# First group of layer 0 normalised and quantized in the key-value stage; its transposed rows kept in device memory and read back

## The chip, the cores and the metric

The kernel is one launch on one core of a Trainium2 chip, written by hand for its five engines: TensorE (PE, with its weight loads PEld), VectorE (DVE), ScalarE (ACT), GpSimd (POOL) and SyncE (SP), which only issues transfers. Each engine runs its own list of instructions in order and waits on semaphores for the others. The metric is the device time of one execution in microseconds (us), the median of several runs.

## The reference

Two layers run one after the other on x of shape (2, 2048, 256), all float32. Layer 0, to which the change belongs:

```python
xn = _layernorm(x, axis=-1)
# attention branch (linear attention), on xn
q, k, v = jnp.split(jnp.einsum('bsd,de->bse', xn, Wqkv) + bqkv, 3, axis=-1)
qp, kp = jax.nn.elu(q) + 1.0, jax.nn.elu(k) + 1.0
kv = jnp.einsum('bsd,bse->bde', kp, v)                 # one sum over all 2048 rows
num = jnp.einsum('bsd,bde->bse', qp, kv)
den = jnp.einsum('bsd,bd->bs', qp, jnp.sum(kp, axis=1))[..., None]
x1 = layer_norm(xn + num / (den + ATTN_EPS), g1, b1)
attn = layer_norm(x1 + (silu(x1 @ Wg + bg) * (x1 @ Wu + bu)) @ Wd + bd, g2, b2)
# feed-forward branch in blockwise fp4 (16 values to a scale), on the same xn
gate, y = fp4_linear(xn, w_gate), fp4_linear(xn, w_up)
ffn = fp4_linear(silu(gate) * y, w_down)
x = x + attn + ffn
```

Layer 1 (softmax attention with 16 heads, and a routed feed-forward) takes x from there and is not touched.

## The kernel before, in words

The 4096 rows are 32 tiles (NT) of 128 rows, in 8 groups (NG) of four. Five stages follow each other, each in a block of its own with a barrier at its end: `phase_kv` and `phase_mix` (layer 0), then `phase_project`, `phase_shift` with `phase_attend`, and `phase_finish` (layer 1).

`phase_kv` (L114 to L424) makes the sum kv, which needs every row, and prepares weights meanwhile. It is a software pipeline of 44 steps, written out by hand: in step s tile s gets its statistics on DVE (L362), tile s-4 is normalised (L375), s-5 is transposed on PE (L246), s-6 is copied from PSUM to SBUF by ACT (`copy_turn`, L302, ring of four tiles `a_xT`), s-7 is projected to key and value (L253), s-8 gets the key's bias on DVE (L382) and its value kept by ACT (`keep_v`, L307), s-9 goes through exp and relu on ACT (L312, L313), s-10 is finished on DVE (L387), and s-11 is summed into kv on PE (L263). In twelve steps DVE also rounds a piece of the fp4 weights (two parts: scales L54 to L60, grid L71 to L83), and in 23 steps PE and ACT transpose a piece of the weights (L271). After tile 15, the first batch's sum is read out of PSUM by DVE (`keep_sums(0)`, L393 and L396), and PE may start the second batch's sum only after that (`sums_kept`, L398). SP loads x and the weights (L206, L201, L209).

`phase_mix` (L469 on) does all the rest of layer 0, a group at a time. The order of its pieces is the table `MIX_HEAD` (the first group's head), a loop over seven turns `MIX_TURN` (the body of group i, then the tail of group i woven with the head of group i+1) and `MIX_LAST`. The pieces: TX transposes the four normalised tiles to `m_xT` (PE L521, copy on ACT L609), Q is the query projection from `m_xT` (L534; its exp and relu on ACT L644 and L645), XQ transposes a quantized tile (L540), F is the fp4 gate and up product (L548), N the attention numerator (L557), HT and FD the transpose of the quantized hidden row (L566) and its down product (L572), TY and G and D the other feed-forward (L528, L586, L592). On DVE `norm_x` (L731) normalises a group, `round_x` (two halves, L54 to L83) quantizes it to `m_xq`, `round_h` quantizes the hidden row, and `attend` reads the same `m_xn` (L779). In the first group all of this starts after the barrier between the two stages. A float32 matmul is two passes on PE, so that one piece Q (two products of 128x512) is four matmul rows in the trace and two in a list of instructions.

Of the kernel before, what the change touches and what calls it, by code (L numbers as in the profile page):

```python
# [112 lines left out]
TURN_FIRST = 14  # L113


def phase_kv(nc, w, T, NT):
# [5 lines left out]
    with ExitStack() as c:  # L122
# [7 lines left out]
        xn, xT = sb("xn", [P, 2 * G, C]), sb("xT", [P, G, CC, P])  # L130
# [66 lines left out]
        def _(sp):  # L197
# [7 lines left out]
            def load_x(g):  # L205
                sp.dma_start(T["x"][:, g * G:(g + 1) * G, :], x_in[g * G:(g + 1) * G, :, :].rearrange("n p c -> p n c")).then_inc(x_loaded[g], 16)  # L206
# [31 lines left out]
            sp.wait_ge(loaded, 16 * (9 + len(T["rows"]) - 1))  # L238

        @blk.tensor  # L240
        def _(pe):
# [110 lines left out]
        def _(dve):  # L352
# [46 lines left out]

            def round_weights(n, part):  # L400
# [7 lines left out]
            for step in range(NT + KV_LAST_LAG):  # L408
                if 0 <= step - 8 < NT:
# [5 lines left out]
                if step - 12 == PER_BATCH - 1:  # L415
                    keep_sums(0)
# [1656 lines left out]
```

## Time and profile before

| what | value |
|---|---|
| median of 3 runs | 2117.89 us (2117.14, 2117.89, 2124.28) |
| the profiled execution | 2123.53 us, its span 2121.8 us |
| mean granted TensorE clock | 0.976 of full |
| PE busy | 1977.0 us (93%) |
| ACT busy | 1399.5 us (66%) |
| DVE busy | 934.9 us (44%) |
| POOL busy | 289.2 us (14%) |
| from the first instruction to the end of `phase_kv` | 0 to about 134 us |
| `phase_mix` | about 134 to 790 us |
| one turn of the loop of `phase_mix` | 79.3 us |

The busy shares are means over stages that have little in common: ACT's 66% is the softmax of layer 1, after 790 us, and is 27 us in a turn of 79 us in `phase_mix`. What bounds the two stages touched has to be read from windows of the trace and from what each engine waited for.

### The profile page before, as it was taken

How to read it: one execution, taken by the hardware profiler on the slowest of the kernel's cores; microseconds unless marked ns; L12 is line 12 of the kernel's file. 1: busy time of each engine (PE TensorE's matmuls, PEld its weight loads, DVE VectorE, ACT ScalarE, POOL GpSimd, SP SyncE). 2: the span in 40 equal slices, each digit the busy share in tenths (PEclk: the TensorE clock that was granted, in tenths of full speed). 3: DMA queues.
4: the chain of work that ended last, by engine and by line, in shares of the span. 5: the costliest groups of instructions: out<-in, count | busy, mean ns of one | idle time of the engine just before them, and what ended most of it. 6: DMA issues, size and time to landing. Idle time of an engine off the chain costs nothing. (4 is left out here: it accounts for less than half of the span.)

```text
span 2121.8 us, 31684 instructions
## 1 busy us (share of the span) xinstructions
PE 1977.0 (93%) x10095; PEld 846.8 (40%) x10095; DVE 934.9 (44%) x2376; ACT 1399.5 (66%) x1944; POOL 289.2 (14%) x321
## 2 busy tenths in 40 slices
PE   6889999999999977886999999999999999999998
PEld 3545665665665644553222222222222222222237
DVE  7857878878878857785123330230000000000003
ACT  2433333333333313777899999999999999999962
POOL 1002303303303313555000000001000000000000
PEclk9999999999999998898999999999999999999999
DMA  9000000000000001234100100101101101101005
GB/s 276 1 1 1 1 0 0 0 0 0 0 0 0 0 1 38 100 125 157 34 25 22 31 22 25 31 16 51 31 15 30 30 15 30 30 15 30 16 0 169
DMA packets 60362, 72.58 MB, mean 34 GB/s; under 512 B 13422, under 2 KB 51864, under 8 KB 60280
## 3 DMA queue, kind: packets, MB, share of 16 engines
q1 hardware_dynamic: 55608, 69.93, 10.9%
q0 software_dynamic: 576, 1.57, 0.2%
q10 hardware_dynamic: 4096, 0.02, 0.2%
q8 instruction: 47, 0.77, 0.2%
q14 instruction: 35, 0.29, 0.0%
HBM read 45.40 MB, written 26.08 MB: 34 GB/s over the span
## 5 line engine op out<-in xcount | busy, mean ns | idle before, releaser
L1500 ACT ACTIVATE s_e<-s_sc 128x1024 f32<-128x1024 f32 (+1 forms) x1056 | 979.9, 1003 | 46.9 <-PE s_sc L1531 39.6
L1544 PE MATMUL s_ob<-s_e,s_v 128*32 128x512 f32 x4096 | 546.9, 606 | 0.1
L1655 DVE COPY s_o<-s_ob 128x512 f32<-128x512 f32 x32 | 22.1, 692 | 665.6 <-PE s_ob L1544 665.6
L1531 PE MATMUL s_sc<-t_q,t_k 99*128 99x512 bf16 x1024 | 270.7, 384 | 13.1 <-DMA t_q<-softmax_shift 11.2
L1531 PE MATMUL s_sc<-s_q,s_k 99*128 99x512 bf16 x1024 | 271.0, 381 | 0.0
L1531 PEld LDWEIGHTS s_sc<-t_q,t_k 99*128 99x128 bf16 x1024 | 80.0, 98 | 263.2 <-ACT s_e L1500 188.6
L1531 PEld LDWEIGHTS s_sc<-s_q,s_k 99*128 99x128 bf16 x1024 | 78.4, 97 | 258.4 <-ACT s_e L1500 202.9
L1544 PEld LDWEIGHTS s_ob<-s_e,s_v 128*32 128x32 f32 x4096 | 80.7, 108 | 218.4 <-ACT s_e L1500 130.7
L662 ACT ACTIVATE m_th<-m_mm,t_bg 128x512 f32<-128x512 f32 (+1 forms) x48 | 33.0, 687 | 129.2 <-PE m_mm L586 125.6
L652 ACT ACTIVATE m_tf<-m_mm 128x352 f32<-128x352 f32 x64 | 29.7, 463 | 128.1 <-PE m_mm L548 128.0
L572 PE MATMUL m_out<-t_wdq,m_hqT 128*128 128x256 f32 (+1 forms) x384 | 94.4, 387 | 1.2 <-ACT m_hqT L609 1.2
L592 PE MATMUL m_out<-t_wd,m_hT 128*128 128x256 f32 (+1 forms) x384 | 94.5, 388 | 0.0
L548 PE MATMUL m_mm<-t_wgq,m_xqT 128*128 128x352 f32 x256 | 90.3, 475 | 3.9 <-DVEq L781 3.9
L548 PE MATMUL m_mm<-t_wuq,m_xqT 128*128 128x352 f32 x256 | 86.2, 459 | 0.0
L572 PEld LDWEIGHTS m_out<-t_wdq,m_hqT 128*128 128x128 f32 (+1 forms) x384 | 69.6, 189 | 23.8 <-issue 12.1
L592 PEld LDWEIGHTS m_out<-t_wd,m_hT 128*128 128x128 f32 (+1 forms) x384 | 69.3, 189 | 23.8 <-issue 15.3
L756 DVE TENSOR_TENSOR m_hf<-m_tf,m_uf 128x352 f32<-128x352 f32 x64 | 44.4, 703 | 73.3 <-ACT m_uf L653 70.2
L586 PE MATMUL m_mm<-m_x1T,t_wg 128*128 128x512 f32 x160 | 76.0, 597 | 0.0
L586 PE MATMUL m_mm<-m_x1T,t_wu 128*128 128x512 f32 x160 | 75.2, 592 | 0.0
L609 ACT COPY m_hqT<-m_tp 128x512 f32<-128x512 f32 x64 | 24.3, 435 | 74.3 <-PE m_tp L566 74.1
L1906 POOL DMA_INDIRECT x_rows<-o_routed,t_slot_row x4 | 4.1, 1018 | 470.7 <-DVE o_routed L1974 470.7
L1006 PE MATMUL p_qk<-t_wqkv,p_xT 128*128 128x512 f32 x128 | 68.0, 658 | 0.0
(305 smaller groups left out, 2596.3 us busy)
## 6 DMA issues: line engine op xcount, KB each, us to landing
qk_parts<-p_partsT SPq DMA_DIRECT2D x48, 256.0 KB, 3.1
t_q<-qk_parts SPq DMA_DIRECT2D x96, 64.0 KB
t_k<-qk_parts SPq DMA_DIRECT2D x96, 64.0 KB
s_q<-qk_parts SPq DMA_DIRECT2D x96, 64.0 KB
s_k<-qk_parts SPq DMA_DIRECT2D x96, 64.0 KB
t_x<-in_L_attn_x SPq DMA_DIRECT2D x8, 512.0 KB, 9.4
xn_rows<-p_xn SPq DMA_DIRECT2D x8, 512.0 KB, 3.8
x_rows<-t_x SPq DMA_DIRECT2D x8, 512.0 KB, 2.9
```

Source lines behind the costliest of these rows:

```text
L548: last = pe.matmul(b[j][:, 0:HALF], xqT[:, t % 2, ch, :], wt[:, ch, half * HALF:(half + 1) * HALF], start=ch == 0, stop=ch == CC - 1)
L572: last = pe.matmul(b[:, 0:C], hqT[0:rows, m, :], T["wdq"][0:rows, m, :], start=m == 0, stop=m == len(FB) - 1)
L586: last = pe.matmul(b[j][0:rows, :], wt[:, ch, r0:r0 + rows], x1T[:, ch, :], start=ch == 0, stop=ch == CC - 1)
L592: last = pe.matmul(b[:, 0:C], hT[0:rows, m, n * P:(n + 1) * P], T["wd"][0:rows, m, :], start=m == 0, stop=m == len(GB) - 1)
L609: return act.copy(dst, tp[n % 2][0:rows, 0:k, :])
L652: act.activation(tf[:, half, :], pair[pk][0][:, 0:HALF], ACT.Silu)
L662: act.activation(th[0:rows, n % 2, :], pair[pk][0][0:rows, :], ACT.Silu, bias=T["bg"][0:rows, n:n + 1])
L756: dve.tensor_tensor(hf[:, half * HALF:(half + 1) * HALF], tf[:, half, :], uf[:, half, :], ALU.mult).then_inc(S["f_gated"].sem, 1)
L1006: last = pe.matmul(qkb[t % 2][:, :], xT[:, t % G, ch, :], T["wqkv1"][:, ch, 0:2 * C], start=ch == 0, stop=ch == CC - 1)
L1500: act.activation(ex_of(s)[:, 0:n], sc[s % BANKS_][:, 0:n], ACT.Exp, scale=D ** -0.5).then_inc(S["exp_done"].sem, 1)
L1531: last = pe.matmul(sc[s % BANKS_][:, j * 512:(j + 1) * 512], ks[h][:, kt * P:(kt + 1) * P], qs[h][:, qc * 512:(qc + 1) * 512], start=True, ...
L1544: last = pe.matmul(ob[h][32 * qc:32 * qc + 32, :], vh[h][:, kt, :], ex_of(s)[:, j * 512:(j + 1) * 512], start=kt == 0, stop=kt == KT - 1)
```

## The change

Four things change.

1. `phase_kv` gets two buffers of four tiles each for the transposed rows instead of a ring of four tiles. When a group's four tiles are in one, ACT issues a transfer from its own queue: group 0 goes to an SBUF tile `first_xT`, groups 1 to 7 go to a new array `xT_rows` in device memory, 512 KB each. ACT reuses a buffer only after its transfer has landed.
2. In steps 30 to 37 of `phase_kv` DVE also normalises the four tiles of group 0 again (into `first_xn`) and quantizes them (into `first_xq`), so that `phase_mix` begins with both there.
3. In `phase_mix` the piece TX is gone in all eight groups. SP reads a group's transposed rows back from `xT_rows` as soon as the Q pieces of the group before are done. In the loop, Q 0 of the next group moves up to the place where TX stood, ahead of FD 3.
4. In `phase_kv`, PE's `sums` goes from the front of a step to its end, and DVE's `keep_sums(0)` to the front of its step. The semaphores of the loads of x are four instead of eight, each used twice.

```diff
+FIRST_STEP = 30
-        xn, xT = sb("xn", [P, 2 * G, C]), sb("xT", [P, G, CC, P])
+        xn, xT = sb("xn", [P, 2 * G, C]), sb("xT", [P, 2, CC, N4])
             def load_x(g):
+                after(sp, x_loaded[g % 4], g // 4 * 16)
...
             for step in range(NT + KV_LAST_LAG):
-                if 0 <= step - 11 < NT:
-                    sums(step - 11)
                 if 0 <= step - 5 < NT:
                     turn(step - 5)
...
                     project(step - 7)
+                if 0 <= step - 11 < NT:
+                    sums(step - 11)
...
             def copy_turn(t):
                 act.wait_ge(turned, t + 1)
-                after(act, kv_ready, t - G + 1)
-                act.copy(xT[:, t % G, :, :], tp[t % 2][:, :, :]).then_inc(xT_copied, 1)
+                g = t // G
+                after(act, kv_ready, t - 2 * G + 1)
+                if g >= 2 and t % G == 0:
+                    act.wait_ge(xT_out[g % 2], g // 2 * 16)
+                act.copy(xT[:, g % 2, :, t % G * P:(t % G + 1) * P], tp[t % 2][:, :, :]).then_inc(xT_copied, 1)
+
+            def store_turned(g):
+                act.wait_ge(xT_copied, G * (g + 1))
+                if g:
+                    act.dma_start(T["xT_rows"][g, :, :], xT[:, g % 2, :, :].rearrange("p c n -> p (c n)")).then_inc(xT_out[g % 2], 16)
+                else:
+                    act.dma_start(T["first_xT"][:, :, :], xT[:, 0, :, :]).then_inc(xT_out[0], 16)
...
                     keep_v(step - 8)
+                if 0 <= step - 9 < NT and (step - 9) % G == 0:
+                    store_turned((step - 9) // G)
                 if 0 <= step - 9 < NT:
                     exp(step - 9)
...
+            def normalise_first(t):
+                dve.tensor_scalar(T["first_xn"][:, t, :], T["x"][:, t, :], T["mv"][:, t, 0:1], T["rstd"][:, t:t + 1], ALU.subtract, ALU.mult).then_inc(o.sem, o.one())
+            def round_first(half, part):
+                rows = T["first_xn"][:, 2 * half:2 * half + 2, :].rearrange("p t c -> p (t c)")
+                to = T["first_xq"][:, 2 * half:2 * half + 2, :].rearrange("p t c -> p (t c)")
+                if part == 0:
+                    fp4_scales(o, dve, rows, P, 2 * C // BLOCK, amax, scale, inv)
+                else:
+                    fp4_grid(o, dve, rows, to, P, 2 * C // BLOCK, scale, inv, qy, qm).then_inc(o.sem, o.one())
...
+                if FIRST_STEP <= step < FIRST_STEP + G:
+                    normalise_first(step - FIRST_STEP)
+                if 0 <= step - FIRST_STEP - G < 4:
+                    half, part = (step - FIRST_STEP - G) // 2, (step - FIRST_STEP - G) % 2
+                    round_first(half, part)
...
-MIX_HEAD = [("TX", 0), ("TX", 1), ("XQ", 0), ("Q", 0), ("Q", 1), ("F", 0), ("F", 1), ("XQ", 1), ("N", 0), ("N", 1), ("HT", 0)]
+MIX_HEAD = [("XQ", 0), ("Q", 0), ("Q", 1), ("F", 0), ("F", 1), ("XQ", 1), ("N", 0), ("N", 1), ("HT", 0)]
-    ("TX", 0, 1), ("TX", 1, 1), ("FD", 3, 0), ("XQ", 0, 1), ("Q", 0, 1), ("Q", 1, 1), ("D", 0, 0), ("F", 0, 1), ("D", 1, 0), ("F", 1, 1), ("XQ", 1, 1),
+    ("Q", 0, 1), ("FD", 3, 0), ("XQ", 0, 1), ("Q", 1, 1), ("D", 0, 0), ("F", 0, 1), ("D", 1, 0), ("F", 1, 1), ("XQ", 1, 1),
...
-        xn, xT = sb("xn", [P, GROUP, C]), sb("xT", [P, CC, N4])
+        xn, xT, xq = T["first_xn"], T["first_xT"], T["first_xq"]
+        @blk.sync
+        def _(sp):
+            for i in range(1, NG):
+                sp.wait_ge(S["pair_ready"].sem, S["pair_ready"].now(i - 1, PAIR_USE["Q", 1] + 1))
+                if i > 1:
+                    sp.wait_ge(xT_loaded, (i - 1) * 16)
+                sp.dma_start(xT[:, :, :].rearrange("p c n -> p (c n)"), T["xT_rows"][i, :, :]).then_inc(xT_loaded, 16)
...
                 elif kind == "Q":
                     b = pair_for(i, kind, n)
+                    if ahead:
+                        pe.wait_ge(xT_loaded, i * 16)
                     for ch in range(CC):
-                        copied(i, "TX", ch)
...
-            norm_x(0, 0)
-            round_x(0, 0)
-            round_x(0, 1)
+            dve.sem_inc(S["xn_ready"].sem, GROUP)
+            dve.sem_inc(S["xq_ready"].sem, 2)
```

PE's list in the loop, from the transposes of the last hidden row (HT 3, `m_hq`) to the first D. Before (TX is `m_xn`, Q is `m_xT`, FD 3 is `m_hqT`, XQ 0 is `m_xq`, D 0 is `m_hT`):

```order
L566 MATMUL m_tp<-t_ident,m_hq 64x128
...
L521 MATMUL m_tp<-t_ident,m_xn 128x128
L509 REGISTER_ALU
L521 MATMUL m_tp<-t_ident,m_xn 128x128 x4
L572 MATMUL m_out<-t_wdq,m_hqT 128x256 x6
...
L540 MATMUL m_tp<-t_ident,m_xq 128x128 x2
...
L534 MATMUL m_mm<-m_xT,t_wqkv 128x512 x3
L589 ISA
L592 MATMUL m_out<-t_wd,m_hT 128x256 x6
```

And in the changed kernel:

```order
L602 MATMUL m_tp<-t_ident,m_hq 64x128
L540 ISA
L568 REGISTER_ALU
L570 MATMUL m_mm<-t_first_xT,t_wqkv 128x512 x2
...
L608 MATMUL m_out<-t_wdq,m_hqT 128x256 x2
L573 ISA
L576 MATMUL m_tp<-t_ident,t_first_xq 128x128 x2
L570 MATMUL m_mm<-t_first_xT,t_wqkv 128x512 x2
L625 ISA
L628 MATMUL m_out<-t_wd,m_hT 128x256 x6
```

The eight transposes are gone, and of the four products of Q two now stand ahead of FD 3 and two behind XQ 0.

DVE's list in `phase_kv` around the read-out of the first batch's sum (`t_kv`), before:

```order
L382 TENSOR_TENSOR a_kb<-a_mm,t_bkv 128x256
L387 SCALAR_TENSOR_TENSOR a_kp<-a_ek,a_rk 128x256
L375 TENSOR_SCALAR a_xn<-t_x,t_mv,t_rstd 128x256
L393 COPY t_kv<-a_acc 128x1 x2
L396 SCALAR_TENSOR_TENSOR t_kv<-t_bkv,t_kv,a_acc 128x256 x2
```

and in the changed kernel:

```order
L410 COPY t_kv<-a_acc 128x1 x2
L413 SCALAR_TENSOR_TENSOR t_kv<-t_bkv,t_kv,a_acc 128x256 x2
L399 TENSOR_TENSOR a_kb<-a_mm,t_bkv 128x256
L404 SCALAR_TENSOR_TENSOR a_kp<-a_ek,a_rk 128x256
L392 TENSOR_SCALAR a_xn<-t_x,t_mv,t_rstd 128x256
```

The read-out moved up over three instructions.

DVE's list at the end of `phase_kv` in the changed kernel, where steps 37 to 39 stand (before there are only the rows `a_kb` and `a_kp`):

```order
L399 TENSOR_TENSOR a_kb<-a_mm,t_bkv 128x256
L404 SCALAR_TENSOR_TENSOR a_kp<-a_ek,a_rk 128x256
L71 TENSOR_TENSOR a_qy<-t_first_xn,a_inv 128x512
L73 TENSOR_SCALAR a_qm<-a_qy 128x512
L75 TENSOR_SCALAR a_qm<-a_qm 128x512
L77 TENSOR_TENSOR a_qy<-a_qy,a_qm 128x512
L79 TENSOR_TENSOR a_qy<-a_qy,a_qm 128x512
L83 TENSOR_TENSOR t_first_xq<-a_qy,a_scale 128x512
L399 TENSOR_TENSOR a_kb<-a_mm,t_bkv 128x256
L404 SCALAR_TENSOR_TENSOR a_kp<-a_ek,a_rk 128x256
L399 TENSOR_TENSOR a_kb<-a_mm,t_bkv 128x256
L404 SCALAR_TENSOR_TENSOR a_kp<-a_ek,a_rk 128x256 x3
```

The last grid part of the new rounding stands between the key biases of tiles 29 and 30.

## Rows read from the trace of the kernel before

**Rows 1.** Busy time of each engine by stretch; the third is one turn.

```profile
core 0: us, PE busy (x) PEld busy (x) DVE busy (x) ACT busy (x) POOL busy (x), PEclk, DMA share, GB/s
30.00:93.00 63.00, 54.03 (x203) 32.67 (x202) 59.14 (x182) 26.95 (x82) 6.11 (x5) 0.96 0.33 93
93.00:132.40 39.40, 39.38 (x155) 24.66 (x153) 18.43 (x54) 19.17 (x56) 1.01 (x1) 1.00 0.00 1
...
212.32:291.64 79.32, 74.99 (x276) 46.58 (x277) 63.88 (x126) 26.36 (x56) 20.40 (x22) 1.00 0.00 0
```

**Rows 2.** PE's waits in one turn (290 to 370): total, times, longest.

```profile
PE m_tp L521 <- ACT m_hqT L609: 1.1, 1, 1.1
...
PE m_tp L540 <- DVE m_xq L83: 0.4, 1, 0.4
```

**Rows 3.** Timeline around TX and Q in one turn: start, length, engine.

```profile
289.64 0.87 PE L566 MATMUL m_tp<-t_ident,m_hq 128*128 128x128 f32 x6
...
291.64 1.11 PE L521 MATMUL m_tp<-t_ident,m_xn 128*128 128x128 f32 x8 [1.13 <-ACT m_hqT L609]
...
292.59 2.95 PE L572 MATMUL m_out<-t_wdq,m_hqT 128*128 128x256 f32 x12
...
295.07 0.69 DVE L83 TENSOR_TENSOR m_xq<-m_qy,m_xscale 128x512 f32<-128x512 f32 x1
...
295.90 0.43 PE L540 MATMUL m_tp<-t_ident,m_xq 128*128 128x128 f32 x2 [0.36 <-DVE m_xq L83]
...
296.17 3.63 PE L534 MATMUL m_mm<-m_xT,t_wqkv 128*128 128x512 f32 x8
...
299.63 2.95 PE L592 MATMUL m_out<-t_wd,m_hT 128*128 128x256 f32 x12
```

**Rows 4.** Timeline of `phase_kv` around the read-out of the first sum.

```profile
89.30 1.39 PE L263 MATMUL a_acc<-a_vb,a_kp 128*128 128x257 f32 x4 [4.41 <-DVEq L398]
...
94.49 0.42 DVE L382 TENSOR_TENSOR a_kb<-a_mm,t_bkv 128x256 f32<-128x256 f32 x1 [1.34 <-PE a_mm L253]
...
98.47 0.38 PE L246 MATMUL a_tp<-t_ident,a_xn 128*128 128x128 f32 x2
```

**Rows 5.** Timeline from the end of `phase_kv` into `phase_mix`.

```profile
128.26 4.17 PE L263 MATMUL a_acc<-a_vb,a_kp 128*128 128x257 f32 x16
128.46 0.42 DVE L382 TENSOR_TENSOR a_kb<-a_mm,t_bkv 128x256 f32<-128x256 f32 x1 [1.83 <-PE a_mm L253]
...
135.52 1.38 DVE L731 TENSOR_SCALAR m_xn<-t_x,t_mv,t_rstd 128x256 f32<-128x256 f32 x4 [1.92 <-issue]
...
136.81 0.68 DVE L54 TENSOR_REDUCE m_xamax<-m_xn 128x32 f32<-128x512 f32 x1
...
142.06 0.68 DVE L54 TENSOR_REDUCE m_xamax<-m_xn 128x32 f32<-128x512 f32 x1
...
142.20 0.69 PE L540 MATMUL m_tp<-t_ident,m_xq 128*128 128x128 f32 x2 [4.47 <-DVE m_xq L83]
...
142.68 6.25 PE L534 MATMUL m_mm<-m_xT,t_wqkv 128*128 128x512 f32 x8
...
148.76 1.35 PE L548 MATMUL m_mm<-t_wgq,m_xqT 128*128 128x352 f32 x4
```

**Rows 6.** Two stretches at the lower clock; the columns are those of Rows 1.

```profile
28.50:31.90 3.40, 3.40 (x6) 1.34 (x5) 3.19 (x15) 1.25 (x4) 0.44 (x1) 0.51 1.07 372
...
142.20:148.70 6.50, 6.50 (x10) 2.96 (x11) 5.57 (x11) 1.64 (x3) 0.00 (x0) 0.55 0.00 1
```

**Rows 7.** SP's issues of loads of x, and landing times of 512 KB transfers.

```profile
0.80 0.46 SPq L206 DMA_DIRECT2D t_x<-in_L_attn_x  x1
...
13.85 4.61 SPq L206 DMA_DIRECT2D t_x<-in_L_attn_x  x1
...
t_x<-in_L_attn_x SPq DMA_DIRECT2D x8, 512.0 KB, 9.4
```

**Rows 8.** The exp of tile 0 on ACT, and DVE's reader of it.

```profile
22.30 0.42 ACT L312 ACTIVATE a_ek<-a_kb 128x256 f32<-128x256 f32 x1
...
26.73 0.41 DVE L387 SCALAR_TENSOR_TENSOR a_kp<-a_ek,a_rk 128x256 f32<-128x256 f32 x1
```

More of the change, by code:

```diff
@@ L139, in phase_kv @@
             "var_ready", "pow_ready", "xn_ready", "turned", "xT_copied", "kv_ready", "k_biased", "v_kept", "k_exp", "kp_ready", "kv_summed", "sums_kept"))
-        x_loaded = [sem(f"x_loaded{g}") for g in range(NG)]
+        x_loaded = [sem(f"x_loaded{g}") for g in range(4)]
         wkv_loaded, gate_loaded, up_loaded, down_loaded, bias_loaded, turn_loaded, col_loaded, loaded = (sem(n) for n in (
             "wkv_loaded", "gate_loaded", "up_loaded", "down_loaded", "bias_loaded", "turn_loaded", "col_loaded", "loaded"))
+        xT_out = [sem(f"xT_out{k}") for k in range(2)]
         rounded, weight_turned, weight_copied, dve_order, const_set, ident_zero, ident_set = (sem(n) for n in (
@@ L238, in _ @@
             sp.wait_ge(loaded, 16 * (9 + len(T["rows"]) - 1))
+            for k in range(2):
+                sp.wait_ge(xT_out[k], NG // 2 * 16)
         @blk.tensor
@@ L252, in project @@
                 for ch in range(CC):
-                    last = pe.matmul(mm[t % 2][:, :], xT[:, t % G, ch, :], T["wqkv"][:, ch, C:3 * C], start=ch == 0, stop=ch == CC - 1)
+                    last = pe.matmul(mm[t % 2][:, :], xT[:, t // G % 2, ch, t % G * P:(t % G + 1) * P], T["wqkv"][:, ch, C:3 * C], start=ch == 0, stop=ch == CC - 1)
                 last.then_inc(kv_ready, 1)
@@ L359, in stats @@
                 if t % G == 0:
-                    dve.wait_ge(x_loaded[t // G], 16)
+                    dve.wait_ge(x_loaded[t // G % 4], t // G // 4 * 16 + 16)
                     dve.wait_ge(o.sem, o.n)
@@ L408, in _ @@
             for step in range(NT + KV_LAST_LAG):
+                if step - 12 == PER_BATCH - 1:
+                    keep_sums(0)
                 if 0 <= step - 8 < NT:
@@ L414, in _ @@
                     normalise(step - 4)
-                if step - 12 == PER_BATCH - 1:
-                    keep_sums(0)
                 if step < NT:
@@ L445 @@
         OUT_USE[_kind, _n] = len(OUT_USE)
-    if _kind in ("TX", "TY", "XQ"):
+    if _kind in ("TY", "XQ"):
         TURN_USE[_kind, _n] = len(TURN_USE)
@@ L470, in phase_mix @@
         th, tu = sb("th", [P, 2, N4]), sb("tu", [P, 2, N4])
-        xq, xqT = sb("xq", [P, GROUP, C]), sb("xqT", [P, 2, CC, P])
+        xqT = sb("xqT", [P, 2, CC, P])
         tf, uf, hf, hq, hqT = sb("tf", [P, 2, HALF]), sb("uf", [P, 2, HALF]), sb("hf", [P, HF]), sb("hq", [P, HF]), sb("hqT", [P, 6, P])
@@ L513, in copied, with step @@
                 pe.wait_ge(S["turn_copied"].sem, S["turn_copied"].now(i, TURN_USE[use] + 1))
-            def step(kind, n, i):
-                if kind == "TX":
-                    b = turn_for(i, kind, n)
-                    for t in range(GROUP):
-                        if n == 0:
-                            pe.wait_ge(S["xn_ready"].sem, S["xn_ready"].now(i, t + 1))
-                        last = pe.transpose(b[:, t, :], xn[:, t, n * P:(n + 1) * P], T["ident"][:, :])
-                    last.then_inc(S["turned"].sem, 1)
-                elif kind == "TY":
+            def step(kind, n, i, ahead=0):
+                if kind == "TY":
                     b = turn_for(i, kind, n)
@@ L598, in _ @@
                 for kind, n, ahead in MIX_TURN:
-                    step(kind, n, i + ahead)
+                    step(kind, n, i + ahead, ahead)
             for kind, n, ahead in MIX_LAST:
@@ L611, in step @@
             def step(kind, n, i):
-                if kind == "TX":
-                    act.wait_ge(S["pair_ready"].sem, S["pair_ready"].before(i, PAIR_USE["Q", 1] + 1))
-                    copy_turn(i, xT[:, n, :].rearrange("p (a b) -> p a b", b=P), (kind, n)).then_inc(S["turn_copied"].sem, 1)
-                elif kind == "TY":
+                if kind == "TY":
                     act.wait_ge(S["pair_ready"].sem, S["pair_ready"].before(i, PAIR_USE["G", 5] + 1))
@@ L729, in norm_x @@
                 for t in range(GROUP):
-                    dve.wait_ge(S["turned"].sem, S["turned"].before(i, TURN_USE["TX", 1] + 1))
                     dve.tensor_scalar(xn[:, t, :], flat(T["x"][:, bass.ds(group * GROUP + t, 1), :]), T["mv"][:, bass.ds(group * GROUP + t, 1), 0],
@@ L2035, in build_program @@
             sb(c0, "kv", [P, 2, CC, C + 1]); sb(c0, "mv", [P, NT, 2]); sb(c0, "rstd", [P, NT])
+            T["xT_rows"] = nc.dram_tensor("xT_rows", [NG, P, CC * N4], F32, kind="Internal").ap()
+            sb(c0, "first_xn", [P, GROUP, C]); sb(c0, "first_xT", [P, CC, N4]); sb(c0, "first_xq", [P, GROUP, C])
             phase_kv(nc, w, T, NT)
```

5 lines of the change are left out of this document (3 added, 2 removed).

## The prediction

> **What bounds the kernel now.** I read the page first, then busy times by stretch, then each engine's waits, then timelines of the places that the change touches. The reader is to see three regimes. In a turn of the loop of `phase_mix` PE is busy 75.0 of 79.32 us, DVE 63.9, ACT 26.4 [rows 1]: PE sets the period, and what is left is a few waits of about 1 us, two of which, 1.1 and 0.4, belong to TX and XQ 0 [rows 2]. In `phase_kv` DVE sets the pace from 30 to 93 us (59.1 busy of 63.0), and PE from 93 to 132.4 us (39.38 of 39.40), where DVE has 21.0 us of room [rows 1]. Between the stages neither does: PE ends its sums at 128.26 + 4.17 = 132.43 and has its next long work at 142.20, when the first quantized half is there [rows 5]. After 790 us nothing changes.
>
> **The loop.** TX goes: eight transposes, 1.11 us with their pipeline, behind a wait of 1.13 us for ACT's copy [rows 3]. That they and the wait come to 2.2 us is not the gain, because XQ 0 behind them also waited, for DVE. Follow the turn: HT 3 ends at 289.64 + 0.87 = 290.51. Now Q 0 follows at once. Two pieces Q, eight passes, take from 296.17 to the start of D 0 at 299.63, 3.46 us, so one takes 1.73 and ends at 292.24. FD 3 took from 292.59 to XQ 0's earliest start, about 2.95 us, and now ends near 295.2. XQ 0 needs the quantized half, which DVE delivers at 295.07 + 0.69 = 295.76, so it starts at 295.90 as before [rows 3]. DVE's chain to that half hangs on the last F and on nothing that was moved. PE now waits 0.7 us there instead of 0.36, but behind XQ 0 only Q 1 is left: D 0 starts at 296.17 + 1.73 = 297.90, 1.73 us earlier. Its other inputs are there (DVE's last product of the hidden tile ends about 297.0 in the timeline), and the next F, its exp on ACT and the rounding of the hidden row all hang on PE from here, so the whole rest moves up. Seven turns: 7 x 1.73 = 12.1 us. Bounds: nothing, if DVE swallows it behind D 0; 7 x (1.13 + 1.11 + 0.36) = 18.2, if the quantized half also came earlier [rows 3]. I take 12.1.
>
> The read-back is a transfer of 512 KB, issued when Q of the turn before is done. The slowest landing of that size in this trace is the 9.4 us of the loads of x, with the queue full [rows 7]; the turn is 79 us. Cost 0, and if that cover went, PE would stand at Q 0 with everything behind it.
>
> **The start of `phase_mix`.** Before: barrier, normalise at 135.52, the first half quantized by 142.1, XQ 0 at 142.20 [rows 5]. Now DVE only signals. From the end of PE's sums to DVE's first instruction were 135.52 - 132.43 = 3.09 us; I keep them and add 0.1. So XQ 0 comes 3.2 us after the sums instead of 9.8: 6.6 us. Next, the eight passes of Q took 148.76 - 142.68 = 6.1 us at a granted clock of 0.55, and 3.46 in the loop [rows 3, 5, 6]; with a gap of 3.2 instead of 9.8 us ahead of them, up to 2.6 us more are to be had. But the clock also stood at 0.51 for the 3.4 us from 28.5 although PE was busy all through them, just after a short gap [rows 6]; I expect one such stretch, costing 1.7 us. Left: 0.9 us, with bounds 0 and 2.6. The path on to HT 0 (F 1, silu, product, rounding) is the same instructions.
>
> The Trainium skill ("TensorE: Matmul & The Clock Gate", Part 1) says that idleness throttles the array to half clock and that where the change falls differs from run to run. By that rule the 2.6 us would be lost or kept by chance; this trace agrees in so far as both levels stand in Rows 6, and the sum by rows above lies between the two.
>
> **`phase_kv`, the middle.** PE stood 4.41 us ahead of the first `sums` of the second batch, waiting for the read-out of the first one [rows 4]. With `sums` last in the step and the read-out first, PE's turn and projection of that step run while DVE still works, and the wait is gone. What is late next is DVE: it is the bound up to 93 us and its list gets no shorter. So DVE's bias at 94.49, which had waited 1.34 us for PE, starts at 93.15 [rows 4], and PE's transpose of the next step, at 98.47, follows the normalisation in that DVE step (0.67 us after its start, 0.41 long) to 94.3. That is 4.2 us, less 0.9 for the sum that now stands behind and not ahead: 3.3. Two steps on, DVE's list (4.33 us with a grid part) is late by 0.6. So PE enters its own regime 2.7 us earlier. Bounds: 0 and 4.4.
>
> **`phase_kv`, the tail.** DVE gets four normalisations of 0.33 us and two roundings of a half, 142.06 - 136.81 = 5.25 us each [rows 5]: 11.8 us. The cover is the 21.0 us of room [rows 1]. Most fits between biases, since PE needs a bias only 3 us after it could be had; but the last grid part (3.7 us) stands between the biases of tiles 29 and 30. I get the bias of tile 31 at 126.2, where it could be at 128.46 - 3.5 = 124.9, and behind it ACT's queue has three pairs of exp and relu left at 0.6 each, then DVE's last product, then PE's last sum. PE ends near 130.4 instead of 132.43: of the 2.7 us, 2.0 are left. Bounds of middle and tail together: -2 (the last grid part fully on the path, no gain in the middle) and 4.4.
>
> **ScalarE's queue and the transfers.** Eight issues join ACT's list ahead of an exp. Behind the issuing instruction are exp and relu of a tile, for which DVE's product waits, and DVE is the bound there. An issue of 512 KB took 0.46 us on SP with the queue empty and 4.61 at worst [rows 7]. The first store comes at about 22.4 us: exp started at 22.30 and DVE read its result only at 26.73 [rows 8], so after 0.8 us of work 3.6 us of slack cover the issue. The second has some 2.5 us, the others come when the loads are over, the last near 122 us and lands before the stage ends. I take 0 and keep 2 us as an upper bound. That a buffer's reuse waits for its landing costs nothing: five steps, over 12 us, against 9.4 [rows 7].
>
> The Trainium skill ("DMA: Bandwidth & Descriptors", "Issuing engines are not separate DMA queues") says that transfers from ScalarE run on the same 16 DMA engines as SyncE's and interleave with them. That speaks against putting stores into the first 50 us, where these engines are full; no row here shows a store beside those loads. By that rule the loads still queued land later by the share of two stores, about 2 us each, and the sum stays as it is, because DVE's only waits for loads lie in the first 13 us.
>
> **The sum.** 12.1 + 6.6 + 0.9 + 2.0 = 21.6 us. The profiled execution took 2123.53 us, its span 2121.8: it would be 2101.9, and lies 5.6 above the median of the runs. Set off against that median, 2117.89 - 21.6 = 2096.3 us.
>
> **Rivals.**
> - *The loop gains nothing.* After D 0 DVE has to round the second half, finish both q tiles and add D 0, and stays as late as it was; then PE waits there. For it: DVE is busy 80% of the turn and PE already waits for it in four places. Against it: between these tasks DVE waits for ACT's silu, which hangs on PE. Gain 21.6 - 12.1 = 9.5: 2108.4 us. Chance 0.10.
> - *The whole clock and all of the middle.* No slow stretch, and PE keeps the full 4.4 us: 21.6 + 1.7 + 2.4 = 25.7: 2092.2 us. For it: the gap is a third as long. Against it: the row at 0.51, and DVE as the bound. Chance 0.17.
> - *ScalarE is held by its stores: slower.* If an issue on ScalarE lasts as long as its transfer's landing in a full queue, 9.4 us [rows 7], against the 3.6 of cover, each of eight stores pushes an exp, DVE's product and PE's sum by 5.8: 46 us lost, 21.6 won, 2142.7 us. It decides from 6.3 us an issue on. For it: SP's issue of 4.61 under load. Against it: SP's issues are mostly near half a microsecond, and six of the eight come when nothing else is in the queue. Chance 0.04.
> - *The rounding isn't hidden.* If the new work on DVE were all on the path, 11.8 us go: gain 9.8, 2108.1 us. Against it: the 21 us of room. Chance 0.05.
>
> **How the numbers follow.** The forecast has 0.64. About 0.5% (10.6 us) is what a measurement of this kernel can tell from no change, so faster means below 2107.3 us. The forecast and the second rival are there (0.81); the first and the fourth lie just above and are half in by their spread (0.06): faster 0.87. Within 0.5%: 0.09. Slower: 0.04. The likeliest case's own range, from its bounds, is 2091 to 2101; up to 2104 it takes in a median that falls higher among runs which before spread from 2117.1 to 2124.3, and down to 2089 the second rival.
>
> **What would show it.** One turn of 77.6 us instead of 79.3, with Q 0 right behind HT 3 and a wait of about 0.7 us at XQ 0 for `first_xq`; XQ 0 of the first group some 3 us after the last sum; no 4.4 us wait at PE's `sums`; the last sum near 130.4; issues of about half a microsecond on ScalarE, without DVE waiting for exp up to 93 us. I would be wrong in the loop if DVE is what D 1, D 2 or HT 0 wait for, and in `phase_kv` if DVE waits for ACT or x, or if PE's last sums wait longer than 2 us in all.

## The result and the profile after

The changed kernel takes 2098.62 us, the median of four runs (2096.03 to 2100.46), against 2118.11 for the kernel before beside it: a ratio of 0.990, 95% interval 0.9884 to 0.9917. In a later job it was 2100.64 against 2123.21, with the same ratio. So it is 1% faster, by 19.5 and 22.6 us. The forecast was 2096.3.

The profiled executions are 25.0 us apart (2123.53 and 2098.50). Of these, 22.1 lie ahead of the first long product of `phase_project` (`p_lb`, at 795.03 before and 772.97 after), and 2.9 behind it, where nothing was changed; the section on the reasons comes back to those.

Busy time by stretch in the changed kernel; the third stretch is one turn of the loop.

```profile
core 0: us, PE busy (x) PEld busy (x) DVE busy (x) ACT busy (x) POOL busy (x), PEclk, DMA share, GB/s
30.00:93.00 63.00, 57.21 (x220) 33.97 (x218) 59.09 (x183) 26.83 (x81) 6.12 (x5) 0.99 0.44 133
93.00:132.40 39.40, 35.02 (x140) 22.27 (x140) 29.52 (x81) 18.64 (x56) 1.82 (x2) 1.00 0.10 41
207.34:284.91 77.57, 73.86 (x268) 45.72 (x268) 64.03 (x127) 25.39 (x52) 20.41 (x22) 1.00 0.02 7
```

Beside [rows 1]: this turn is 1.75 us shorter. In `phase_kv` DVE has 59.1 us of work up to 93 us as before, and from there on 29.5 instead of 18.4: that is the rounding of the first group. PE has less left after 93 us because it did more before.

PE in `phase_kv`, where it stood 4.41 us before [rows 4]; then PE and DVE at the end of that stage, and PE's first pieces of `phase_mix`. Timeline rows: start, length, engine, line, operation, and in brackets the idle time just before with what ended it.

```profile
87.85 1.10 PE L268 MATMUL a_acc<-a_vb,a_kp 128*128 128x257 f32 x4 [0.30 <-DVEq L415]
93.80 0.44 PE L251 MATMUL a_tp<-t_ident,a_xn 128*128 128x128 f32 x2 [1.28 <-DVE a_xn L392]
100.81 0.44 PE L251 MATMUL a_tp<-t_ident,a_xn 128*128 128x128 f32 x2 [0.32 <-DVE a_xn L392]
...
123.70 0.69 DVE L83 TENSOR_TENSOR t_first_xq<-a_qy,a_scale 128x512 f32<-128x512 f32 x1
124.18 4.97 PE L268 MATMUL a_acc<-a_vb,a_kp 128*128 128x257 f32 x20
124.98 0.41 DVE L399 TENSOR_TENSOR a_kb<-a_mm,t_bkv 128x256 f32<-128x256 f32 x1
...
132.98 0.44 PE L576 MATMUL m_tp<-t_ident,t_first_xq 128*128 128x128 f32 x2 [3.83 <-DVEq L861]
133.25 5.29 PE L570 MATMUL m_mm<-t_first_xT,t_wqkv 128*128 128x512 f32 x8
138.38 1.35 PE L584 MATMUL m_mm<-t_wgq,m_xqT 128*128 128x352 f32 x4
```

The wait for the read-out is 0.30 us, and what came late next is DVE's normalised tile, at 93.80. The last sum ends at 124.18 + 4.97 = 129.15 (before 132.43 [rows 5]). XQ 0 of the first group starts at 132.98 instead of 142.20.

The place in the loop, and PE's waits in one turn (290 to 370: total, times, longest):

```profile
282.45 1.65 PE L608 MATMUL m_out<-t_wdq,m_hqT 128*128 128x256 f32 x6
284.91 0.44 PE L576 MATMUL m_tp<-t_ident,t_first_xq 128*128 128x128 f32 x2 [0.81 <-DVE t_first_xq L83]
285.19 1.88 PE L570 MATMUL m_mm<-t_first_xT,t_wqkv 128*128 128x512 f32 x4
286.91 2.95 PE L628 MATMUL m_out<-t_wd,m_hT 128*128 128x256 f32 x12
...
PE m_tp L602 <- DVE m_hq L83: 1.1, 1, 1.1
PE m_tp L563 <- ACT m_x1T L652: 1.0, 1, 1.0
PE m_tp L576 <- DVE t_first_xq L83: 0.8, 1, 0.8
PE m_mm L584 <- DVEq L812: 0.5, 1, 0.5
```

Beside [rows 2, 3]: the wait of 1.1 us at the transposes is gone, the one at XQ 0 grew from 0.36 to 0.81, and four rows of Q instead of eight stand between XQ 0 and D 0.

The stores on ScalarE's queue: the first two and the last of the eight, with the time of the issue.

```profile
21.63 0.52 ACTq L317 DMA_DIRECT2D t_first_xT<-a_xT  x1
36.22 0.36 ACTq L315 DMA_DIRECT2D xT_rows<-a_xT  x1
...
120.40 0.33 ACTq L315 DMA_DIRECT2D xT_rows<-a_xT  x1
```

### The profile page after: what moved, and what is told of

Same layout as the page of the kernel before. It is cut to its first block and busy times, and to the rows that moved or that the text cites. A ratio compares the mean times of both kernels' runs of the same rounds, so it can differ in the third digit from the quotient of the medians.

```text
span 2096.8 us, 31489 instructions
## 1 busy us (share of the span) xinstructions
PE 1964.2 (94%) x10031; PEld 838.2 (40%) x10031; DVE 934.1 (45%) x2376; ACT 1391.9 (66%) x1928; POOL 289.9 (14%) x321
## 3 DMA queue, kind: packets, MB, share of 16 engines
q1 hardware_dynamic: 56616, 73.60, 11.7%
## 5 line engine op out<-in xcount | busy, mean ns | idle before, releaser
L1685 DVE COPY s_o<-s_ob 128x512 f32<-128x512 f32 x32 | 22.1, 691 | 665.3 <-PE s_ob L1574 665.3
```

## The experiments

Two readings of each kernel are used: the median of its runs, and one mark in its profile, the start of the first `p_lb` less the start of ACT's second copy of a value in `phase_kv` (22.04 before, 21.62 after), so that the arrival of the first x, which differs by up to 0.4 us, drops out. "Rest" is from that `p_lb` to the end of the span; none of the kernels changes anything there. How well a mark repeats is shown by the three kernels that were profiled twice: to 0.8 us before (e8), to 0.1 in the changed kernel (e9) and in e5 and e10.

| kernel | median, us (of before beside it) | mark, us | rest, us |
|---|---|---|---|
| before | 2118.11 | 772.99 | 1326.8 |
| after | 2098.62 (2118.11) | 751.35 | 1323.8 |
| e1_sums_only | 2118.46 (2121.13) | 769.47 | 1322.6 |
| e2_q0_behind | 2110.51 (2121.13) | 763.03 | 1324.1 |
| e3_round_in_mix | 2105.62 (2121.13) | 756.92 | 1325.8 |
| e4_two_stores | 2099.63 (2121.13) | 751.50 | 1326.0 |
| e5_q1_ahead | 2093.70 (2118.78) | 746.35 | 1320.8 |
| e6_filler | 2097.48 (2118.78) | 751.30 | 1323.0 |
| e7_round_earlier | 2100.10 (2118.78) | 750.51 | 1326.0 |
| e8_before_again | 2124.29 (one run) | 773.80 | 1326.7 |
| e9_after_again | 2100.64 (2123.21) | 751.45 | 1323.8 |
| e10_q1_ahead_again | 2092.34 (2123.21) | 746.31 | 1321.0 |
| e11_filler_longer | 2095.40 (2123.21) | 749.75 | 1323.3 |
| e12_both | 2092.01 (2120.67) | 744.39 | 1323.9 |

**e1_sums_only**: the kernel before with the new order of the fourth part of the change alone (the semaphores of the loads stay eight).

```diff
-                if 0 <= step - 11 < NT:
-                    sums(step - 11)
                 if 0 <= step - 5 < NT:
                     turn(step - 5)
...
                     project(step - 7)
+                if 0 <= step - 11 < NT:
+                    sums(step - 11)
...
+                if step - 12 == PER_BATCH - 1:
+                    keep_sums(0)
                 if 0 <= step - 8 < NT:
                     bias(step - 8)
```

> Kernel before with only the fourth part of the change: PE's sums last in a step, the read-out of the first batch's sum first in its step. My theory: PE's wait of 4.41 us at 89.30 shrinks to about 0.3, DVE stays the bound up to 93 us, PE enters its own regime some 2.7 us earlier, and without new work on DVE at the end nothing is given back: the last sum ends at about 129.5 (before 132.43) and the time falls by 2.5 to 3 us. Rival: DVE's list sets the end too, and the last sum stays within 1 us of 132.4, no gain. Nothing else in the trace should move.

The ratio is 0.9983 (0.9974 to 0.9992): 3.6 us from its interval's middle, 2.7 by the medians. From ACT's second value copy to the end of the last sum it took 107.24 us, before 110.39, and in the changed kernel 107.53. So the new order alone gives 3.15 us (3.9 against the second profile of the kernel before, which took 111.14), and the rest of the change takes 0.29 of them back. e3 below has the stores and the shared semaphores but not the rounding, and took 107.21, so it is the rounding that costs the 0.3. Its last key bias shows why it is so little:

```profile
124.64 0.42 DVE L382 TENSOR_TENSOR a_kb<-a_mm,t_bkv 128x256 f32<-128x256 f32 x1 [1.83 <-PE a_mm L253]
```

DVE had waited 1.83 us for PE there; with the rounding in front of it the same bias starts at 124.98 without a wait.

**e2_q0_behind**: the changed kernel, but Q 0 stays behind XQ 0. TX is still gone.

```diff
-    ("Q", 0, 1), ("FD", 3, 0), ("XQ", 0, 1), ("Q", 1, 1), ("D", 0, 0),
+    ("FD", 3, 0), ("XQ", 0, 1), ("Q", 0, 1), ("Q", 1, 1), ("D", 0, 0),
```

> Changed kernel, but in the loop Q 0 stands behind XQ 0 again (FD 3, XQ 0, Q 0, Q 1); TX stays away. Theory (XQ 0 is fixed by DVE's quantized half): a turn is 79.3 us as before although eight transposes and a wait are gone, PE's wait at XQ 0 grows to about 2.5 us, and the time is 12 us above the changed kernel. Rival (what counts is PE's removed work): a turn of 77.1 to 77.6 us and the time of the changed kernel.

The same place in its turn:

```profile
281.97 3.05 PE L608 MATMUL m_out<-t_wdq,m_hqT 128*128 128x256 f32 x12 [1.04 <-ACT m_hqT L645]
286.24 0.44 PE L576 MATMUL m_tp<-t_ident,t_first_xq 128*128 128x128 f32 x2 [1.22 <-DVE t_first_xq L83]
286.51 3.61 PE L570 MATMUL m_mm<-t_first_xT,t_wqkv 128*128 128x512 f32 x8
```

The next XQ 0 stands at 365.44, so the turn is 79.20 us. The same turn, from XQ 0 to XQ 0, was 79.31 before and is 77.46 in the changed kernel: with 1.1 us of transposes less, it is 0.11 shorter than before. The time went into waits, 1.04 for ACT's copy (1.13 before) and 1.22 for DVE (0.36 before); I had expected all of it, 2.5 us, at XQ 0. The mark is 11.7 us later than in the changed kernel. This carries the main step of the prediction: taking TX away is worth nearly nothing, and moving Q 0 into its place is worth 1.74 us a turn.

**e3_round_in_mix**: the changed kernel, but DVE normalises and quantizes the first group behind the barrier, as before.

```diff
-                if FIRST_STEP <= step < FIRST_STEP + G:
-                    normalise_first(step - FIRST_STEP)
-                if 0 <= step - FIRST_STEP - G < 4:
-                    half, part = (step - FIRST_STEP - G) // 2, (step - FIRST_STEP - G) % 2
-                    round_first(half, part)
...
-            dve.sem_inc(S["xn_ready"].sem, GROUP)
-            dve.sem_inc(S["xq_ready"].sem, 2)
+            norm_x(0, 0)
+            round_x(0, 0)
+            round_x(0, 1)
```

> Changed kernel, but the first group is normalised and quantized after the barrier again, as before; stores, read-back and order of the loop are kept. Theory: XQ 0 of the first group comes 9.8 us after the last sum instead of 3.8, and its Q runs wholly at the lower clock (about 6.1 us for eight passes, 5.1 in the changed kernel); the last sum comes up to 1 us earlier than 129.15, since DVE has less to do. Net 6 us slower than the changed kernel. Rival (rounding on DVE is not hidden in the key-value stage): the last sum comes 3 us or more earlier and the net loss is 3 us or less.

XQ 0 comes 9.99 us after the last sum:

```profile
138.99 0.69 PE L571 MATMUL m_tp<-t_ident,t_first_xq 128*128 128x128 f32 x2 [9.99 <-DVE t_first_xq L83]
```

9.99 - 3.83 = 6.16, less the 0.3 that `phase_kv` gives back, is 5.9; the mark is 5.6 us later. The medians differ by 7.0, taken in two jobs. The rival is out: the last sum came 0.3 us earlier, not 3.

**e4_two_stores**: the changed kernel with every store issued twice, the second time to an array that nobody reads.

```diff
                     act.dma_start(T["first_xT"][:, :, :], xT[:, 0, :, :]).then_inc(xT_out[0], 16)
+                act.dma_start(T["xT_twice"][g, :, :], xT[:, g % 2, :, :].rearrange("p c n -> p (c n)")).then_inc(xT_out[g % 2], 16)
```

> Changed kernel with every store of transposed rows issued twice, the second time to a further array in device memory (4 MB more, 8 more issues on ScalarE). Theory: an issue lasts 0.35 to 0.5 us on ScalarE and lies inside the slack, the landings (2.6 to 7.5 us) inside five steps; the time stays within 1 us of the changed kernel, and the last sum at about 129 to 129.5. Rival (stores are paid for on ScalarE or in full transfer queues): each of the eight costs 0.4 us or more, together 3 us or more.

ACT at the first store (its exp follows), and DVE's product that needs that exp, in this kernel; then what the issues held up ACT's exps in all (total, times, longest), and DVE's waits for ACT:

```profile
21.82 0.52 ACTq L317 DMA_DIRECT2D t_first_xT<-a_xT  x1
22.37 0.60 ACTq L318 DMA_DIRECT2D xT_twice<-a_xT  x1
23.02 0.42 ACT L328 ACTIVATE a_ek<-a_kb 128x256 f32<-128x256 f32 x1 [0.84 <-issue]
...
26.51 0.41 DVE L405 SCALAR_TENSOR_TENSOR a_kp<-a_ek,a_rk 128x256 f32<-128x256 f32 x1
...
ACT a_ek L328 <- issue: 6.4, 8, 2.2
...
DVE a_kp L405 <- ACT a_rk L329: 1.0, 3, 0.5
```

With one store the exp is held up 0.20 us, with two 0.84, and DVE comes for its result three us later either way. Six of the second issues took 0.45 or 0.46 us, but the one at 52.02 took 2.15 and held its exp up 2.24, more than the 0.5 us that I had allowed for. Even so DVE's waits for ACT between 20 and 134 us are 1.0 us in both kernels (the last row; 0.9 before), and the mark moves by 0.15 us. Twice as many stores cost nothing that can be seen, and that the first eight cost nothing up to the last sum is what e3 and e1 show (107.21 us with them, 107.24 without).

**e5_q1_ahead** and **e10_q1_ahead_again**: one more step in the direction that e2 confirmed. PE waits 0.8 us at XQ 0, and Q 1 hangs on nothing there but a free bank.

```diff
-    ("Q", 0, 1), ("FD", 3, 0), ("XQ", 0, 1), ("Q", 1, 1), ("D", 0, 0),
+    ("Q", 0, 1), ("FD", 3, 0), ("Q", 1, 1), ("XQ", 0, 1), ("D", 0, 0),
```

> Changed kernel, but in the loop Q 1 stands ahead of XQ 0 (Q 0, FD 3, Q 1, XQ 0, D 0), so that PE has work while DVE ends the quantized half. Theory: PE's wait of 0.8 us at XQ 0 goes, seven times: a turn of 76.8 us instead of 77.6, the time 5 to 6 us below the changed kernel. Rival (DVE, through the second half and the q tiles, or ACT is what the rest of the turn hangs on): the turn stays at 77.6 and waits grow at D 1, D 2 or HT 0.

> Both q pieces ahead of XQ 0 in the loop, once more, beside the changed kernel in one job. If the 0.65 us of each turn (77.57 to 76.92, the wait at XQ 0 gone) are real and seven of them add up, it is 4.6 us faster than the changed kernel, near 2094.0 us. If the difference so far was the scatter of the slow stretches of the clock in the later stages (its profile had 2.8 us less in the routed feed-forward), it is within 1.5 us of it.

```profile
282.85 1.98 PE L570 MATMUL m_mm<-t_first_xT,t_wqkv 128*128 128x512 f32 x4
...
284.67 0.38 PE L576 MATMUL m_tp<-t_ident,t_first_xq 128*128 128x128 f32 x2
284.98 3.05 PE L628 MATMUL m_out<-t_wd,m_hT 128*128 128x256 f32 x12
```

XQ 0 (here in e5) waits no more, and the one of the turn before stood at 207.75: 76.92 us a turn, 0.65 less. PE's other waits in a turn did not grow (1.1, 1.0 and 0.5 us), so the rival is out. The mark is 5.0 us earlier in e5 than in the changed kernel, and 5.1 in e10 than in e9. The medians are 4.9 us (beside the first measurement) and 8.3 us (in one job) below the changed kernel's. Only about 5 us of the second can be this mechanism; of the rest, 2.8 us in the profiles lie behind `p_lb`, where nothing differs.

**e7_round_earlier**: the new rounding starts in step 28 instead of 30, to clear DVE's last biases.

```diff
-FIRST_STEP = 30
+FIRST_STEP = 28
```

> Changed kernel with the rounding of the first group two steps earlier in the key-value stage (steps 28 to 35). Theory: the last grid part no longer stands between the biases of tiles 29 and 30, PE's last sums are its bound, and the last sum ends 0 to 0.5 us earlier than 129.15; but the first two normalisations fall where DVE is the bound and may cost 0.7 us; net within 1 us. Rival (the tail is given back in full): 1.5 us or more gained.

The last bias does wait for PE again (1.83 us at 125.32), but the transpose at about 101 us now waits 0.96 for DVE instead of 0.32. Seen from ACT's second value copy, the last sum ends 0.3 us later than in the changed kernel, where I had expected up to 0.5 earlier. No gain: what DVE no longer holds up at the end it holds up where it is itself the bound. (The mark is 0.8 earlier, because the clock was slow for less of this execution's first group.)

**e6_filler**, **e9_after_again**, **e11_filler_longer**: the clock at the start of `phase_mix`. e6 puts one product that nobody reads behind PE's last sum and one at the start of `phase_mix`; e11 puts two and one; e9 is the changed kernel again.

```diff
                     sums(step - 11)
+            pe.wait_ge(weight_copied, len(order))
+            pe.matmul(bank[0][:, :], T["wqkv"][:, 0, C:C + P], T["wqkv"][:, 1, C:3 * C], start=True, stop=True)
...
+            pe.matmul(outb[0][:, :], T["wqkv"][:, 0, C:C + P], T["wqkv"][:, 1, C:3 * C], start=True, stop=True)
             for kind, n in MIX_HEAD:
```

> Changed kernel with two products that no one reads (128x512, float32, 0.86 us each at full clock), one behind PE's last sum and one at the start of phase_mix, so that PE is idle for less in a row ahead of the first XQ 0. Theory (the gap of 3.8 us is what lowers the granted clock at 134 us): Q of the first group runs at full clock, its eight passes take 3.5 us instead of 5.1, and the time falls by 1 to 1.6 us or, if the lower stretch at 152 to 157 us also moves, a little more. Rival (the stretch comes anyway): no gain, or a loss of up to 0.9 us by the barrier waiting for PE.

> The changed kernel once more, beside the next one. My reading of the traces so far: the first-group XQ 0 comes 3.83 us after PE's last sum, the turn is 77.57 us, and the time is 2098.6 us give or take 2. The clock term: XQ 0 of the first group to the third XQ (the one behind the first pair of m_z transposes) took 30.20, 29.80, 30.31, 29.56, 30.08 and 28.96 us in six kernels with a gap of 3.8 us or less ahead of it, and 30.13, 29.84, 29.82 and 30.21 in four with 10 us. If the slow stretches only change place, this run gives 29 to 30.4 again; if the short gap does win 0.9 us, it gives under 29.3.

> The changed kernel with two unread 128x512 products behind PE's last sum and one at the start of phase_mix, so that PE's idle time there is cut from 3.8 us in one piece to two pieces of about 0.4 (with one product each they were 1.45 and 0.42, and the eight passes of Q still took 5.1 us at a granted clock of 0.69). If the slow stretch answers to idle time just ahead of it, Q now takes 3.5 us and the clock there is 1. If it comes whatever stands in that gap, as I now think, Q takes 5 to 6 us as before, or as much is lost after HT 0. In time: 1.1 us faster by the one, no change (within 1 us) by the other.

PE in e6, between the stages:

```profile
131.83 1.10 PE L633 MATMUL m_out<-t_wqkv 128*128 128x512 f32 x2 [1.45 <-PEq L123]
133.35 0.66 PE L578 MATMUL m_tp<-t_ident,t_first_xq 128*128 128x128 f32 x2 [0.42 <-DVEq L864]
133.81 5.10 PE L572 MATMUL m_mm<-t_first_xT,t_wqkv 128*128 128x512 f32 x8
```

and in e11:

```profile
129.00 1.02 PE L292 MATMUL a_wt<-t_wqkv 128*128 128x512 f32 x2
129.86 1.02 PE L293 MATMUL a_wt<-t_wqkv 128*128 128x512 f32 x2
131.66 1.10 PE L634 MATMUL m_out<-t_wqkv 128*128 128x512 f32 x2 [0.78 <-PEq L123]
133.18 0.44 PE L579 MATMUL m_tp<-t_ident,t_first_xq 128*128 128x128 f32 x2 [0.42 <-DVEq L865]
133.46 3.60 PE L573 MATMUL m_mm<-t_first_xT,t_wqkv 128*128 128x512 f32 x8
```

With 1.45 and 0.42 us of idle time left, Q still took 5.1 us, and e6 gained nothing: its mark is 0.05 us earlier, where 1 to 1.6 was expected. With 0.78 and 0.42 it took 3.6, at full clock, and again in e12. So I was wrong before e11, in thinking that the slow stretch comes whatever stands there. Whether it is the shorter idle time or the one more product that did it, these runs don't separate. From XQ 0 of the first group to the third XQ, e11 took 28.35 us and e9 30.25. The mark is 1.7 us earlier than in e9, where 1.1 was expected. The medians differ by 5.2, of which, again, only some 1.7 can be this.

**e12_both**: e5 and e11 together.

> Both q pieces ahead of XQ 0 in the loop, and the three unread products around the stage boundary. If the two gains add up, the turn is 76.92 us (0.65 less than the changed kernel, seven times: 4.6 us) and XQ 0 of the first group to the third XQ is 28.4 us instead of 30.2 (1.8 us): 6.4 us faster than the changed kernel, whose medians were 2098.6 and 2100.6, so 2092 to 2094; the first loop turn starts near 206 us. If the time given back by the clock is taken again in the later stages, it is 2094 to 2096, and the trace shows the same two markers with a longer stretch from p_lb to the first s_sc than 217 us.

The mark is 7.0 us earlier than in the changed kernel, so both gains (5.0 and 1.7) add up, with 0.3 to spare. The median, 2092.01 us (2089.18 to 2093.61), is the lowest of all, with a ratio to the kernel before of 0.9865 (0.9846 to 0.9884). That it beats both kernels is clear. That it beats e5 and e10 (2093.70 and 2092.34) the runs can't tell.

**e8_before_again**: the kernel before, unchanged, for a second profile. I expected its times up to 800 us to agree within 0.5 us with the first profile, and `phase_project` and what follows to differ by up to 5 us from run to run; the rival was that `phase_project` is longer in each profile of the kernel before. It went against me on both counts. The first `p_lb` came 0.75 us later, at 795.78. That arose behind the 4.4 us wait at the read-out, where the same four passes took 1.39 us in the first profile [rows 4]:

```profile
89.23 2.05 PE L263 MATMUL a_acc<-a_vb,a_kp 128*128 128x257 f32 x4 [4.41 <-DVEq L398]
```

The slow stretch behind that wait is in both profiles (granted clock 0.61 from 89.30 to 92.50 us in the first, 0.50 from 89.8 to 93 in this one) and began earlier here. The one at 28.5 us [rows 6] is not in this profile, where the clock is 1.00 over the same 3.4 us.

Behind `p_lb`, where I had expected the scatter, the two agree within 0.1 us: 1326.8 and 1326.7 us. The same holds for the changed kernel (1323.8 and 1323.8, in e9) and for e5 and e10 (1320.8 and 1321.0).

## Why the prediction was right, and where its steps were off

The forecast was a gain of 21.6 us ahead of `phase_project`. The mark moved by 772.99 - 751.35 = 21.64. That these agree to 0.04 is luck: the terms miss in both directions, and between the second profiles of the two kernels the mark moved by 22.35. What was right is the mechanism of the two large terms.

| term | forecast, us | measured, us |
|---|---|---|
| `phase_kv` | 2.0 | 2.86 (3.6 by e8 and e9) |
| start of `phase_mix` | 6.6 | 5.94 |
| clock in the first group | 0.9 | 0.0 |
| loop and its end | 12.1 | 12.8 |

- **The loop.** Right, and for the reason given. XQ 0 stays pinned by DVE (0.81 us of wait where 0.7 was foreseen), and everything behind it moves up by one piece Q: 1.75 us in the first turn, forecast 1.73. e2 shows that it is this and not the missing transposes. The rival that DVE swallows the gain behind D 0 is out: PE's waits on D 1, D 2 and HT 0 are what they were. (Its count of four places where PE already waited for DVE was one too many: it was three, and two for ACT.) The later turns gained a little more: from the first turn's XQ 0 to the last turn's are 475.89 us before and 464.94 after, so that six turns gave 10.95, and from there to `p_lb` are 102.56 and 100.68, another 1.88. Together that is the 12.8.
- **The start of `phase_mix`.** The mechanism was right and its size 0.7 too large. The step that failed is "I keep them and add 0.1": from PE's last sum to XQ 0 are 3.83 us, not 3.2. In e3, where DVE still has work there, its first instruction came 3.32 us after the last sum instead of 3.09; so 0.2 of the 0.6 is a later start of DVE, and the other half microsecond lies between that moment and XQ 0, where I had put 0.1. In e6 PE itself was through the barrier at 131.83, and DVE's signal let it go on only 1.5 us later.
- **The clock.** The step that failed is the price. Q of the first group did get shorter, 5.13 us from its start to F 0 where it had been 6.08 [rows 5]. But from XQ 0 of the first group to XQ 0 of the first turn both kernels took the same: 216.58 - 142.20 = 74.38 and 207.34 - 132.98 = 74.36. Part of that stretch is in these rows, the first two of the kernel before, the others of the changed one:

```profile
163.13 2.40 PE L548 MATMUL m_mm<-t_wgq,m_xqT 128*128 128x352 f32 x4
165.37 1.35 PE L548 MATMUL m_mm<-t_wuq,m_xqT 128*128 128x352 f32 x4
...
151.39 1.54 PE L602 MATMUL m_tp<-t_ident,m_hq 128*128 128x128 f32 x6 [4.42 <-DVE m_hq L83]
152.75 2.71 PE L584 MATMUL m_mm<-t_wgq,m_xqT 128*128 128x352 f32 x4
155.26 2.30 PE L584 MATMUL m_mm<-t_wuq,m_xqT 128*128 128x352 f32 x4
157.40 2.95 PE L608 MATMUL m_out<-t_wdq,m_hqT 128*128 128x256 f32 x12
```

  At full clock these two products take 1.35 us each. Ahead of HT 0 stands a gap of 4.4 us which the change left alone, and the slow stretch behind it now lasted over both products, where before the second one ran at full clock. e9 repeats this to 0.1 us. It isn't the only way it can go with a gap of 3.83 us: in e2 and e4 the eight passes of Q took 5.9 and 6.2 us, as with the long gap, and the second product behind HT 0 ran at full clock, and in e7 Q took 5.1 and the second product was at full clock as well. In the seven profiles with a gap of 3.83 us (after, e2, e4, e5, e7, e9, e10) XQ 0 to the third XQ took 29.0 to 30.3 us, 29.8 on average; in the four with the long gap (before, e1, e3, e8) 29.8 to 30.2, and 30.0 on average. So shortening the gap from 10 to 3.8 us was worth 0.2 us, if anything. What did help is in e11 and e12: next to no idle time there, with three more products. And the stretch at 28.5 us by which I had priced the loss at 1.7 us [rows 6] is absent from the second profile of the kernel before. The Trainium skill ("TensorE: Matmul & The Clock Gate", Part 1) says that idleness throttles the array; these traces agree: slow stretches stand behind the gaps of 10, 4.4 and 3.83 us, and in the one profile of e6 behind gaps of 1.45 and 0.42.
- **`phase_kv`.** Two steps were off, each by some 0.4 us. The middle went as worked out up to PE's transpose at 93.80 (forecast 94.3, of which 0.4 is the earlier arrival of x), but of the 0.6 us that I took off for DVE's list two steps on PE waited only 0.32, at 100.81: e1 gained 3.15 us and not 2.7. I also overlooked that the 4.4 us wait had a slow stretch of the clock behind it (PE's next two transposes took 0.63 us, and 0.44 in the changed kernel, where the wait is 0.30), so part of what the new order gives is clock; how much I have not worked out, but the 0.75 us by which e8 is later is this stretch alone. The tail gave back 0.3 us and not 0.7. The step that failed there is the bias of tile 31: I had it 1.3 us later than it could be (126.2 against 124.9), and seen from ACT's second value copy it came 0.55 later than in e1. The mistake was to push the biases behind a full grid part. DVE had idle time in front of the bias (1.83 us in e1), and the grid part used it up.
- **ScalarE's queue and the transfers.** Nothing, as taken. The issues were 0.33 to 0.52 us, well under the 6.3 us at which the slower rival would have begun, and e4 doubled them for nothing. The loads of x still queued landed 1.2 us later (median), where about 2 was worked out, and no engine waited for them. The read-back of 512 KB took 0.32 us to issue on SP, landed in 3.3 us (median), and no engine waited for it.
- **The rounding isn't hidden.** Out: 0.3 us of 11.8 was on the path (e1 against after).
- **From the profile to the median.** The sum was worked out in the profiled execution and set off against the median of three runs, 2117.89, which lay 5.6 us below it. Three runs were too few for that: the 42 runs of the kernel before in all jobs average 2121.0 us (2117.1 to 2124.3), and the eight of the changed kernel 2099.6, a gain of 21.4. Set off against 2121.0 the forecast would have been 2099.4. The medians of four or five runs in the table can be off by as much, and differ from what the marks show by up to 3.5 us.
- **The rest behind `p_lb`.** The forecast put nothing there, and it stays open: 3 us less in the changed kernel than before, 1320.8 to 1326.8 us over the fourteen profiles, and yet the same within 0.2 us in both profiles of a kernel (e8, e9, e10). So it doesn't change from one profile to the next, and it doesn't follow the change either: from `p_lb` to the first `s_sc`, the first product of layer 1's attention, are 217.8 us before and 215.2 after, but 217.3 in e4, and the first products of the routed feed-forward (`o_h`, 32 rows) took 14.0 us in e5 and e10 and 16.1 to 17.0 in the other twelve. The instructions there are the same in all kernels, and the slow ones stand in stretches of lower granted clock (`o_h`: 0.69 from 2024 to 2030 us in the changed kernel, 1.00 from 2014 to 2036 in e5). What sets where such stretches fall no run here shows.

## What to carry to other kernels

When an instruction goes from an engine that is the bound, look at what comes behind it: if the next one is pinned by another engine, the time turns into a wait, as in e2, and the gain is only made by filling the place with work that had stood behind the pinned instruction. Before paying for work on a second engine, look for its idle time in front of each due instruction: 11.8 us of rounding cost 0.3 here, since DVE had been waiting for PE. Where the clock costs something after a stage boundary, a shorter gap may be worth nothing, while three products that nobody reads, placed so that hardly any gap is left, gave 1.7 us; two of them gave nothing. And before a sum is set off against a median, see how many runs the median is of.

## What was not expected of the hardware

- Issuing a transfer of 512 KB held ScalarE's queue for 0.33 to 0.36 us, with 0.52 for the first one. The stores to device memory landed in 2.6 us (median). The two issued at 21.63 (to SBUF) and 36.22, which met the loads of x still coming, took 7.5 and 7.0, and those loads took 11.6 us (median, from 15 us on) to land instead of 10.4, which cost no engine anything. Two issues in a row were 0.8 to 1.1 us together, but 2.5 once (e4, at 51.67).
- A slow stretch of the clock that was shortened at one place was longer at the next one, 19 us later, behind an idle time that nobody had touched: 0.95 us won in Q and 0.2 in the transposes ahead of it, 1.2 lost behind HT 0, and the same in the second profile (e9). In e2 and e4, with the same gap, Q was as slow as with the long one.
- Two profiles of one kernel, taken in different jobs, agreed within 0.2 us over the last 1320 us and more of the program, while kernels that have the same instructions there differed by up to 6 us.
- Between two idle times of 1.45 and 0.42 us and two of 0.78 and 0.42 lies the difference between Q at a granted clock of 0.69 (133.0 to 138.5 us in e6, one profile) and at 1.00 (the same stretch in e11 and in e12). Whether the longer of the two, their sum or the one more product in e11 decides it stays open.
